# A fused adaLN block on eight cores: the same stages in another order on every engine

### Which function is being tuned?

```python
mod = (silu(c) @ wmod).reshape(16, 6, 1, 256)
sa, ca, ga, sb, cb, gb = (mod[:, n] for n in range(6))
ga, gb = (sign(g) * max(abs(g), 0.25) for g in (ga, gb))
h = layernorm(x) * (1 + ca) + sa                   # x: 16 x 512 x 256
# attention: 16 heads of 16, chunks of 64 tokens, log-decay g per head and token
q, k, v = rmsnorm(h @ Wq), rmsnorm(h @ Wk), rmsnorm(h @ Wv)
gt = log_sigmoid(h @ Wgt) / 16                     # per chunk: bc = cumsum(gt), B = bc[-1]
A = (q @ k.T) * where(tril, exp(bc_i - bc_j), 0)   # inside a chunk
o = A @ v + (q * exp(bc)) @ S                      # S: state from the chunks before
S = exp(B) * S + (k * exp(B - bc)).T @ v
x = x + ga * ((silu(h @ Wg) * rmsnorm(o)) @ Wo)
h = layernorm(x) * (1 + cb) + sb                   # feed-forward with a token shift
xr, xk = (mu * h + (1 - mu) * shift(h) for mu in (mu_r, mu_k))
x = x + gb * (sigmoid(xr @ W_r.T) * (square(relu(xk @ W_k.T)) @ W_v.T))
```

### What does the change do?

The lists of all five engines are put in another order. Every stage is still there once, and no function changes. The diff is cut to the parts named below; the long run of attention units keeps its order on TensorE but for the places of `head_eps` and `head_norm`.

```diff
         sync=[
-            ("queries", 0), (("decay_parts", 6), 1), ("queries", 1), (("query_rows", 0), 0), (("query_rows", 0), 1),
+            ("queries", 0), (("decay_parts", 6), 1), (("query_rows", 0), 0), (("query_rows", 0), 1), ("queries", 1),
...
         gpsimd=[
-            ("decay_products", 1), ("decay_products", 0), ("query_decays", 0), ("gated_outputs", 0), ("gated_outputs",
-            1), ("query_decays", 1), (("split_weights", 0), 0), (("split_weights", 2), 0), ("token_shift", 0),
-            ("token_shift", 1), (("split_weights", 1), 0), ("ffn_out", 0)],
+            ("decay_products", 0), ("query_decays", 0), ("decay_products", 1), ("gated_outputs", 0), (("split_weights",
+            0), 0), ("query_decays", 1), (("split_weights", 1), 0), ("gated_outputs", 1), ("token_shift", 0),
+            ("token_shift", 1), (("split_weights", 2), 0), ("ffn_out", 0)],
         scalar=[
...
-            ("kv_copies", 1), ("exp_table", 0), ("query_eps", 1), (("exponents", 0), 0), ("raw_gates", 0),
-            (("exponents", 0), 1), (("exponents", 1), 0), (("exponents", 1), 1), (("exponents", 2), 0), (("exponents",
-            2), 1), ("gate_copies", 1), (("exponents", 3), 0), (("exponents", 3), 1), ("query_eps", 0), (("exponents",
...
+            ("gates", 1), ("exp_table", 0), (("exponents", 0), 0), (("exponents", 0), 1), (("exponents", 1), 0),
+            ("raw_gates", 0), (("exponents", 1), 1), (("exponents", 2), 0), ("query_eps", 0), ("query_eps", 1),
+            (("exponents", 2), 1), (("exponents", 3), 0), ("gate_copies", 1), (("exponents", 3), 1), (("exponents", 4),
...
         tensor=[
...
-            1), ("keys", 0), ("values", 0), ("keys", 1), ("values", 1), ("key_decays", 0), ("key_tokens", 0),
-            ("decay_products", 0), ("key_decays", 1), ("decay_products", 1), ("key_tokens", 1), ("gate_products", 0),
-            ("chunk_products", 0), ("gate_products", 1), ("chunk_products", 1), (("exponents", 0), 0), (("scores", 0),
-            0), (("exponents", 0), 1), (("scores", 0), 1), ("raw_gates", 0), ("second_modulation", 0), (("cross", 0),
...
-            (("cross", 2), 0), (("exponents", 3), 0), (("attend", 2), 0), (("head_eps", 0), 1), (("scores", 3), 0),
...
-            (("attend", 7), 0), (("head_norm", 0), 1), (("cross", 7), 1), (("head_norm", 1), 0), (("head_eps", 1), 1),
-            (("attend", 7), 1), (("attention_out", 0), 0), (("attention_out", 1), 0), (("head_norm", 1), 1),
-            (("keep_clock", 5), 0), (("attention_out", 0), 1), (("attention_out", 1), 1), ("modulate2", 0),
-            (("keep_clock", 10), 0), ("modulate2", 1), ("ffn_keys", 0), ("ffn_keys", 1), ("receptance", 0),
+            1), ("keys", 0), ("values", 0), ("keys", 1), ("values", 1), ("key_decays", 0), ("decay_products", 0),
+            ("key_tokens", 0), ("key_decays", 1), ("decay_products", 1), ("gate_products", 0), ("key_tokens", 1),
+            ("chunk_products", 0), ("gate_products", 1), ("chunk_products", 1), (("exponents", 0), 0),
+            ("second_modulation", 0), ("raw_gates", 0), (("scores", 0), 0), (("exponents", 0), 1), (("scores", 0), 1),
...
+            (("cross", 2), 1), (("exponents", 3), 1), (("attend", 2), 1), (("scores", 3), 1), (("head_eps", 0), 0),
...
+            (("cross", 7), 0), (("head_eps", 1), 0), (("attend", 7), 0), (("cross", 7), 1), (("head_eps", 1), 1),
+            (("attend", 7), 1), (("head_norm", 1), 0), (("head_norm", 1), 1), (("attention_out", 0), 0),
+            (("attention_out", 1), 0), (("attention_out", 0), 1), (("attention_out", 1), 1), (("keep_clock", 5), 0),
+            ("modulate2", 0), (("keep_clock", 10), 0), ("modulate2", 1), ("ffn_keys", 0), ("ffn_keys", 1),
...
         vector=[
-            (("arg_constants", 0), 0), ("norm1_stats", 0), ("logit_weights", 0), (("arg_constants", 1), 0), ("norm1",
-            0), ("first_modulation", 0), ("norm1_stats", 1), (("round_weights", 0), 0), ("norm1", 1), ("modulate1", 0),
...
-            0), 0), (("norm2_stats", 1), 0), (("head_norm", 1), 1), ("norm2", 0), (("add_input", 0), 1), (("add_input",
-            1), 1), (("norm2_stats", 0), 1), (("norm2_stats", 1), 1), ("token_shift", 0), ("norm2", 1), (("mix", 0), 0),
-            (("mix", 1), 0), (("mix", 2), 0), ("token_shift", 1), (("mix", 0), 1), (("mix", 3), 0), (("mix", 1), 1),
-            (("mix", 2), 1), (("ffn_squares", 0), 0), (("ffn_squares", 0), 1), (("mix", 3), 1), (("split_operand", 0),
...
+            ("norm1_stats", 0), ("first_modulation", 0), (("arg_constants", 0), 0), (("arg_constants", 1), 0), ("norm1",
+            0), ("logit_weights", 0), ("norm1_stats", 1), (("round_weights", 0), 0), ("norm1", 1), ("modulate1", 0),
...
+            1), 0), (("norm2_stats", 0), 0), (("norm2_stats", 1), 0), (("add_input", 0), 1), ("norm2", 0),
+            (("add_input", 1), 1), (("norm2_stats", 0), 1), (("norm2_stats", 1), 1), ("token_shift", 0), ("norm2", 1),
+            (("mix", 0), 0), (("mix", 1), 0), ("token_shift", 1), (("mix", 2), 0), (("mix", 0), 1), (("mix", 1), 1),
+            (("mix", 2), 1), (("mix", 3), 1), (("mix", 3), 0), (("split_operand", 0), 1), (("split_operand", 1), 1),
...
```

More of the change, by code:

```diff
@@ L57, in stage_orders @@
+            ("token_shift", 1), (("split_weights", 2), 0), ("ffn_out", 0)],
         scalar=[
-            ("norm1", 0), (("round_weights", 0), 0), ("norm1", 1), (("round_weights", 1), 0), ("modulate1", 0),
-            ("modulate1", 1), ("queries", 0), (("round_weights", 3), 0), ("decay_logits", 1), (("round_weights", 2), 0),
+            ("norm1", 0), (("round_weights", 0), 0), ("norm1", 1), ("modulate1", 0), (("round_weights", 1), 0),
+            (("round_weights", 3), 0), (("round_weights", 2), 0), ("modulate1", 1), ("decay_logits", 1), ("queries", 0),
@@ L60, in stage_orders @@
             ("queries", 1), ("keys", 0), (("value_copies", 0), 0), (("value_copies", 1), 0), ("keys", 1),
-            (("value_copies", 0), 1), (("value_copies", 1), 1), ("key_tails", 0), ("key_tokens", 0), ("scale_logs", 0),
-            ("key_tails", 1), ("decay_products", 0), ("key_scale", 0), ("key_tokens", 1), ("scale_logs", 1),
-            ("decay_products", 1), ("key_scale", 1), ("silu_table", 0), ("gates", 0), ("kv_copies", 0), ("gates", 1),
-            ("kv_copies", 1), ("exp_table", 0), ("query_eps", 1), (("exponents", 0), 0), ("raw_gates", 0),
@@ L65, in stage_orders @@
-            (("exponents", 0), 1), (("exponents", 1), 0), (("exponents", 1), 1), (("exponents", 2), 0), (("exponents",
-            2), 1), ("gate_copies", 1), (("exponents", 3), 0), (("exponents", 3), 1), ("query_eps", 0), (("exponents",
-            4), 0), (("heads_out", 0), 0), (("exponents", 4), 1), (("heads_out", 0), 1), (("exponents", 5), 0),
-            (("exponents", 5), 1), (("head_norm", 0), 0), (("exponents", 6), 0), (("exponents", 6), 1), (("exponents",
-            7), 0), (("exponents", 7), 1), (("heads_out", 1), 0), (("head_norm", 0), 1), (("head_norm", 1), 0),
@@ L70, in stage_orders @@
-            (("heads_out", 1), 1), (("head_norm", 1), 1), ("norm2", 0), ("modulate2", 0), ("norm2", 1), ("modulate2",
-            1), (("relu", 0), 0), (("split_operand", 0), 1), (("relu", 0), 1), (("split_operand", 1), 1), (("relu", 1),
-            1), (("relu", 1), 0), (("split_operand", 2), 0), (("split_operand", 3), 0), ("sigmoid", 0),
+            (("value_copies", 0), 1), (("value_copies", 1), 1), ("key_tails", 0), ("decay_products", 0), ("key_tokens",
+            0), ("scale_logs", 0), ("key_tails", 1), ("key_scale", 0), ("decay_products", 1), ("key_tokens", 1),
@@ new lines, in stage_orders @@
+            ("scale_logs", 1), ("key_scale", 1), ("silu_table", 0), ("kv_copies", 0), ("gates", 0), ("kv_copies", 1),
+            ("gates", 1), ("exp_table", 0), (("exponents", 0), 0), (("exponents", 0), 1), (("exponents", 1), 0),
+            ("raw_gates", 0), (("exponents", 1), 1), (("exponents", 2), 0), ("query_eps", 0), ("query_eps", 1),
+            (("exponents", 2), 1), (("exponents", 3), 0), ("gate_copies", 1), (("exponents", 3), 1), (("exponents", 4),
+            0), (("heads_out", 0), 0), (("exponents", 4), 1), (("heads_out", 0), 1), (("exponents", 5), 0),
@@ new lines, in stage_orders @@
+            (("exponents", 5), 1), (("exponents", 6), 0), (("exponents", 6), 1), (("head_norm", 0), 0), (("exponents",
+            7), 0), (("head_norm", 0), 1), (("exponents", 7), 1), (("heads_out", 1), 0), (("heads_out", 1), 1),
+            (("head_norm", 1), 0), (("head_norm", 1), 1), ("norm2", 0), ("modulate2", 0), ("norm2", 1), ("modulate2",
+            1), (("relu", 0), 0), (("relu", 1), 0), (("split_operand", 0), 1), (("relu", 0), 1), (("split_operand", 1),
+            1), (("relu", 1), 1), (("split_operand", 2), 0), (("split_operand", 3), 0), ("sigmoid", 0),
@@ L80, in stage_orders @@
-            0), (("exponents", 1), 0), (("attend", 0), 0), (("scores", 1), 0), (("cross", 0), 1), (("exponents", 1), 1),
```

(69 more changed lines are left out.)

### Where does the old version spend its time?

How to read it: one execution, slowest core, us unless ns; L and a number is a source line. 1 busy time by engine, 2 the same in 40 slices (tenths; PEclk the granted TensorE clock), 3 DMA queues, 4 the chain that set the end, 5 groups by cost and what they waited for, 6 DMA issues and landing times.

```text
span 131.3 us, 4364 instructions; the slowest of 8 cores (127.2 to 131.3 us)
## 1 busy us (share of the span) xinstructions
PE 117.7 (90%) x1591; PEld 77.4 (59%) x1591; DVE 90.6 (69%) x203; ACT 68.8 (52%) x130; POOL 31.9 (24%) x61
## 2 busy tenths in 40 slices
PE   0697989999999999999959999999999599999980
PEld 0256448889886786474525445555868244489970
DVE  5568999368995799497416654624699999677572
ACT  4713560996569995852565337438150841357600
POOL 5655600000000190000059970000000409100070
PEclk9997799999999999995999999999999977999998
DMA  1989999979666100000065000000000000000026
GB/s 12 189 272 329 260 317 367 384 269 329 124 114 105 33 12 5 0 5 5 18 179 144 9 0 5 5 5 5 0 2 0 0 0 0 0 0 5 0 80 240
DMA packets 10900, 12.57 MB, mean 96 GB/s; under 512 B 1968, under 2 KB 7808, under 8 KB 10880
## 3 DMA queue, kind: packets, MB, share of 16 engines
q1 hardware_dynamic: 10880, 12.30, 32.6%
HBM read 5.79 MB, written 1.05 MB: 52 GB/s over the span
## 4 chain that ended last, share of the span: by engine, by line
PE 74%; DVE 7%; DMA 5%; issue 4%; ACT 4%; SPq 2%; POOL 1%; DVEq 1%; ACTq 0%; POOLq 0%
PE ps L844 13%; PE ps L1090 8%; PE ps L1025 8%; PE ps L1129 7%; PE ps L1101 6%; DMA w_gt<-in_L_attn_Wgt 5%; PE ps L1060 4%; PE ps L933 4%; PE ps L1010 4%; PE ps L1050 4%; PE ps L1080 3%; DVE x_buf L1207 3%; PE ps L993 2%; PE ps L896 2%; PE ps L1075 2%
## 5 line engine op out<-in xcount | busy, mean ns | idle before, releaser
L1368 DVE TENSOR_TENSOR x_buf<-ps,x_buf 128x512 f32<-128x512 f32 x16 | 11.1, 691 | 13.6 <-PE ps L1025 11.2
L756 ACT ACTIVATE x_buf<-ps,kv_scale_log 128x512 f32<-128x512 f32 x16 | 11.0, 685 | 11.8 <-PE ps L1010 11.8
L830 PE MATMUL ps<-chunk_keep 128*128 128x512 bf16 x35 | 10.4, 452 | 4.5 <-DVE chunk_keep L1169 4.5
L1025 PE MATMUL ps<-q_masked,k_buf 64*64 64x256 f32 x128 | 11.7, 417 | 0.1
L830 PEld LDWEIGHTS ps<-chunk_keep 128*128 128x128 bf16 x35 | 4.0, 115 | 9.9 <-issue 7.9
L419 POOL TENSOR_TENSOR q_masked<-k_buf 128x512 f32<-128x512 f32 x2 | 2.8, 1407 | 28.5 <-ACT k_buf L786 28.5
L607 POOL COPY chunk_decay<-h_buf 128x224 f32<-128x224 f32 x4 | 2.2, 580 | 28.9 <-ACT h_buf L739 28.9
L1129 PE MATMUL ps<-q_masked,w_fk 128*128 128x512 f32 x16 | 8.8, 712 | 0.3 <-DVE q_masked L1411 0.3
L852 PE MATMUL ps<-ident,x_buf 128*128 128x128 f32 x32 | 5.9, 318 | 2.5 <-DVE x_buf L1207 2.5
L1256 DVE TENSOR_SCALAR arg_rhs<-mask_rhs,head_bias 128x512 bf16<-128x512 bf16 x16 | 6.3, 412 | 2.1 <-POOL head_bias L553 2.1
L1060 PE MATMUL ps<-x_buf,v_pairs 64*32 64x64 f32 x512 | 7.8, 228 | 0.0
(11 more groups left out here) (191 smaller groups left out, 292.8 us busy)
## 6 DMA issues: line engine op xcount, KB each, us to landing
q_masked<-state SPq DMA_DIRECT2D x1, 2048.0 KB, 11.1
q_masked<-state SPq DMA_DIRECT2D x2, 1024.0 KB, 9.2
wmod_or_x<-in_L_wmod SPq DMA_DIRECT2D x4, 256.0 KB, 7.1
q_masked<-late SPq DMA_DIRECT2D x16, 64.0 KB, 2.4
wmod_or_x<-in_L_attn_x SPq DMA_DIRECT2D x8, 128.0 KB, 2.5
out<-k_buf SPq DMA_DIRECT2D x3, 256.0 KB, 2.3
x_buf<-in_L_attn_x SPq DMA_DIRECT2D x2, 256.0 KB, 4.6
x_buf<-in_L_attn_x SPq DMA_DIRECT2D x1, 512.0 KB, 7.7
```

The lines of the kernel that those rows point to most:

```text
L756: a.activation(probs[e][:, u % 2, :], bank(e, 2), ACT.Exp, scale=1.0 / GATE_NORM, bias=kv_scale_log[e][:, t:t + 1]).then_inc(decay_ready[e ...
L830: mm(dst, chunk_keep[:, 0:P], chunk_keep[:], start=True, stop=True)
L1025: last = mm(bank(e, r)[chunk_rows(c), 0:SCORE_COLS].rearrange("p (h n) -> p h n", h=GROUP), kT[e][chunk_rows(r), half, cols], q_masked[e][ ...
L1368: v.tensor_tensor(part, scores_of(e), part, ALU.mult).then_inc(probs_ready[e], 1)
```

### How fast was the old version?

| | before |
|---|---|
| median of the runs | 133.23 us |
| profiled execution, its time | 132.86 us |
| its span, slowest core (0) | 131.3 us |
| spans of the 8 cores | 127.2 to 131.3 us |
| mean granted TensorE clock of the cores | 0.948 to 0.987 |
| TensorE matmul busy | 117.7 us (90%), 1591 instructions |
| VectorE busy | 90.6 us (69%) |
| ScalarE busy | 68.8 us (52%) |
| GpSimd busy | 31.9 us (24%) |
| chain that ended last: TensorE | 74% |

### What was predicted before the run?

The prediction took TensorE to bound the kernel and counted what stands between its instructions: 133.2 - 0.7 - 0.2 - 0.4 + 0.3 = 132.2 us, with a range of 129.9 to 134.4 us.

### Did it help?

The edit cost 1.9% of the run time.

After the change the kernel takes 135.81 us (median of 11 runs, 135.42 to 137.02) beside 133.33 us before (10 runs): ratio 1.0194, interval 1.0146 to 1.0243. It is slower by 2.5 us, beyond the upper end of the range that was predicted; the two profiled executions are 3.1 us apart (132.86 and 135.96). Medians are over all runs, while a ratio leaves out runs in a slower state that some executions of every kernel here fall into, so it can differ a little from the quotient of two medians.

The account below looks back on a forecast made before the run.

Parts of the forecast that it names:

- The gate copies: 65-70 us: a 1.4 us TensorE gap ends with ScalarE's gate copies, now put behind other work; half counted gained, 0.7 us.
- The start: First modulation and two constant fills of 0.35 us now precede the first normalization, which TensorE awaits: 0.3 us lost.
- The gate products ahead of the key tokens: Gate products follow the decay products directly instead of waiting for key tokens; 0.24 us idle in 35-40 us, about 0.2 won.
- The modulation products ahead of the scores: Two modulation products, formerly between scores and first cross, run ahead of the scores and cover the first exponents: about 0.4 us won.
- The attention output: Clock-keeping matmuls leave the path, but the first element's second norm, 1.39 us, now precedes VectorE's second input addition: 0.
- The clock, taken as kept: Low-clock stretches in 60-65 and 105-110 us, costing about 1.2 and 1.7 us, were both taken to remain.
- The strongest way named for a slower result: Start wait or second receptance mix opens a gap, about 1 us, low stretch 1.7 us: 135.9 us; over 2% slower 0.08.

### Why was the prediction wrong?

The prediction was 132.2 us, 129.9 to 134.4, with 0.08 for slower by over 2%; measured were 135.81 us beside 133.33, a ratio of 1.0194. The main cause is the order of the early stages: TensorE reached the first cross 3.25 us later (medians of the eight cores, 57.08 to 60.33). With only the stages up to the first cross in the new order the kernel took 1.0268 of the time of before, with only the later ones in the new order 0.9947. Within the early stages four places make up the loss, and putting these four back brought the ratio to 1.0010 (0.9946 to 1.0074). In the sum the loss at the start was sized far too small, and two terms of the middle, put down as gains, were losses.

- **The gate copies, 0.7 us to be won: near in size by luck, the wait misread.** All later orders together gave 0.7 us (ratio 0.9947). But the 1.4 us of idle TensorE that the prediction read as a wait for these copies was no such wait: the program has that matmul wait for a VectorE step that was done at 60.8 us, and TensorE came to its wait instructions only at 67.4 us. And 1.4 us was the slowest core's alone; on the others it was 0.4 to 0.7 us, and on one 0.1. After the change the idle time at this place is 0.67 us instead of 0.74 (medians). Which of the later orders made the 0.7 us is not shown.
- **The start, 0.3 us to be lost: mis-sized.** The first query product came 1.45 us later (19.71 to 21.16). The prediction priced two constant fills, which had stood ahead of the first normalization before as well, and it set them beside a wait of 2.5 us, of which only 1.1 us stand at the start. New is that VectorE waits there for TensorE's first modulation product, 2.8 us on the slowest core, and that the logit weights, now behind the first normalization, push back the second: the transposes of element 1 came 1.1 us later. On four cores the stretch at 0.50, which before had met transposes and filler matmuls, then met the decay logits, which took 2.5 to 3.0 us instead of 2.2. One of them, core 1, before and then after (stretch, busy times, then granted clock, DMA share, GB/s):

```profile
13.00:16.00 3.00, 3.00 (x11) 1.10 (x9) 2.67 (x12) 1.45 (x5) 1.90 (x7) 0.59 1.01 289
17.00:20.00 3.00, 2.61 (x13) 1.57 (x12) 2.79 (x7) 1.88 (x3) 0.00 (x0) 1.00 0.94 263
```

```profile
18.00:21.00 3.00, 3.00 (x9) 2.03 (x9) 2.46 (x6) 2.65 (x5) 0.00 (x0) 0.50 1.04 324
```

- **The gate products ahead of the key tokens, 0.2 us to be won: the wrong sign.** The 0.24 us of idle time that were priced stand in 35 to 40 us, mostly inside the key tokens of element 0; the gate products began at 42.6 us. The chunk products then stood still for 1.1 to 1.4 us on every core, because VectorE came to the key scale 1.9 to 2.3 us later, counted from the first query product: the query decays (1.05 us) had moved ahead of it, and the key tokens ahead of it waited 0.5 to 1.1 us for a transfer on every core, before on two only. The prediction read TensorE's list there and not VectorE's. With the key scale ahead of both the first chunk product came at 46.95 instead of 48.03 us; VectorE then waited 1.58 us for ScalarE, where the decay products (1.03 us) had moved ahead of what the key scale needs.
- **The modulation products ahead of the scores, 0.4 us to be won: the wrong sign.** From the first exponents to the first cross it took 5.5 us before and 6.4 after; no row was given for the 0.4. Another swap had been overlooked: ScalarE's gates now stand behind the chunk-state copies, which wait for the last chunk product. With the products back behind the scores alone, TensorE waited 1.2 us for these gates and the kernel took 136.58 us; with the gates back too, and the start and the key scale, the wait was gone.
- **The attention output, nothing to be won: right as a sum.** From the first cross to the first FFN key product 46.67 us before and 46.52 after. That VectorE's second normalization takes what the clock-keeping matmuls leave free is not shown apart.
- **The clock, taken as kept: half right.** The mean of the eight cores' granted clocks is 0.962 before and 0.955 after in the two traces, and over the timed runs 0.960 to 0.967 and 0.950. So a little was lost, but the greater part moved, onto work that counts: the gate product on three cores (3.4 to 3.6 us instead of 1.96), the decay logits on four. With only the start put back the stretches met the gate product on five cores and ate most of the 1.3 us won there. The clock is not the main cause: with only the modulation products put back the kernel took 136.58 us at a mean of 0.957 over its runs, with the start and the key scale put back as well 133.29 us at 0.955.

The strongest way named for a slower result, 135.9 us by a longer wait at the start and one more low stretch, came out at about the right time by luck. Its wait at the start was real; its price was a clock stretch like the one at 105 us and a gap, while the runs showed stages standing in line on VectorE and ScalarE, and no single gap.

### What carries over to other kernels?

Where in-order lists are rearranged, follow for each busy engine what now stands ahead of the stages that feed it, on the other engines' lists as well: a stage that waits for a transfer or for the last of a series of products charges its wait to all behind it. Read such traces over all cores by the times at which landmarks are reached; waits and low-clock stretches of the slowest core are partly its own. A releaser that the profile names is inferred: look in the program for what the instruction waits for, and when that was done. And put back halves first: two runs told that the whole loss lay before the first cross and that the rest of the change was worth keeping.

### What was not expected of the hardware?

- The low-clock stretch is not tied to a place in the program. In kernels with the same stages 0.50 (1.2 GHz) met the start's filler, the decay logits, the gate product or the attention units, on one core and not on its neighbour. With the modulation products out of its way the stretch came later: after the change three cores had a mean of 0.79 in 54 to 62 us and all had 1.00 in 62 to 70; with the products behind the scores none fell below 0.99 in 54 to 62, and in 62 to 70 four cores had 0.79 or 0.80 and one 0.59.
- Before and after, the end of the program has a mean granted clock of 0.81 on some cores and 1.00 on others. Before, in 112 to 120 us, cores 2 and 1 of the same die:

```profile
112.00:120.00 8.00, 8.00 (x47) 7.36 (x46) 5.06 (x8) 4.04 (x7) 0.00 (x0) 0.81 0.01 2
...
112.00:120.00 8.00, 8.00 (x56) 7.61 (x55) 5.92 (x10) 5.26 (x9) 0.00 (x0) 1.00 0.01 2
```

  The Trainium skill, page "TensorE: Matmul & The Clock Gate", section on the clock gate (Part 1), tells of a peak-current limit of 13/16 of the clock that holds for a whole die. The trace agrees with the level, 0.81; that a whole die is held it does not show, as two cores of the same die stood at 1.00. From the receptance to the last matmul it takes 13.8 to 14.1 us on the cores at 0.81 and 12.2 or 12.3 on the others; four cores stood there before and six after. It is no cause of the result by itself: with the early orders put back it was six cores as well, and the kernel took 132.02 us.
